# Moving each unit's weighing behind the next unit's scores, putting the maximum first on VectorE, and dividing the end of the program anew

### What does this kernel compute?

```python
def ref(q, k, v, wq, wk, wv, wo, gamma, beta, mask):      # q = x, k = v = ctx
    qs = (q @ wq).reshape(Bq, Lq, H, HD).transpose(0, 2, 1, 3)
    ks_ = (k @ wk).reshape(Bq, Lk, H, HD).transpose(0, 2, 1, 3)
    vs = (v @ wv).reshape(Bq, Lk, H, HD).transpose(0, 2, 1, 3)
    scores = jnp.einsum('bhqd,bhkd->bhqk', qs, ks_) / jnp.sqrt(jnp.float32(HD))
    scores = jnp.where(mask[:, None, :, :], -jnp.inf, scores)
    attn_w = jax.nn.softmax(scores, axis=-1)
    attn = jnp.einsum('bhqk,bhkd->bhqd', attn_w, vs)
    attn = attn.transpose(0, 2, 1, 3).reshape(Bq, Lq, H * HD)
    out = attn @ wo + q
    mu = jnp.mean(out, axis=-1, keepdims=True)
    var = jnp.mean((out - mu) ** 2, axis=-1, keepdims=True)
    return (out - mu) / jnp.sqrt(var + EPS) * gamma + beta
```

### Which lines change?

On TensorE `weigh(u - 1)` now stands behind `take_max_off(u)`; only the last two units' stand where each unit's stood. ScalarE and VectorE follow: `guess_recip(u - 1)` comes behind `exps(u)`, the copy of v behind the copy of the maxima, and `reduce_max` ahead of every other work of a unit. Tile 4 goes from VectorE to ScalarE and GpSimd. Tile 5 (`in_psum`) gets its residual by a matmul with the identity into PSUM, in place of an addition on VectorE; its last step on GpSimd comes behind the power of the last two tiles, and its store is issued last.

```diff
--- before.py
+++ after.py
@@ -34,7 +34,7 @@
     PIECES = B // PB
     UNITS = B * NG
     TILES = B * QT
-    LATE = [TILES - 2 * QT, *range(TILES - QT, TILES)]
+    LATE = list(range(TILES - QT, TILES))
     EARLY = [n for n in range(TILES) if n not in LATE]
     LAST = TILES - QT
     WARM = 6
@@ -137,8 +137,12 @@
                 return sc[:, t, 0:D]
             return (p_a if (b, t) == (B - 2, 1) else p_b)[:, 0:D]
 
+        def in_psum(b, t):
+
+            return b * QT + t > LAST - 2
+
         def z_of(b, t):
-            return out_bank(b, t) if b == B - 1 else z[b % 2][:, t, :]
+            return out_bank(b, t) if in_psum(b, t) else z[b % 2][:, t, :]
 
         s_xT = [sem(f"s_xT{b}") for b in range(B)]
         s_x = [sem(f"s_x{b}") for b in range(B)]
@@ -219,7 +223,7 @@
             for b in range(1, B):
                 load_x(b)
 
-            for n in range(TILES):
+            for n in [*range(LAST - 1), *LATE, LAST - 1]:
                 b, t = divmod(n, QT)
                 if n in EARLY:
                     sp.wait_ge(s_y_early, EARLY.index(n) + 1)
@@ -298,16 +302,15 @@
             pool.tensor_scalar(one_block[:, :], worst[:, :], 0.0, None, ALU.is_le).then_inc(s_one_block, 1)
 
             for n in range(LAST):
-                if n in LATE:
+                power(*divmod(n, QT))
+                if 0 < n < LAST - 1:
                     affine_of(*divmod(n - 1, QT))
-                power(*divmod(n, QT))
-                if n and n not in LATE and n - 1 in EARLY:
-                    affine_of(*divmod(n - 1, QT))
-            affine_of(*divmod(EARLY[-1], QT))
+            affine_of(*divmod(LAST - 2, QT))
 
             pool.wait_ge(s_var, TILES)
             pool.tensor_tensor(rstd[1][:, :], var_eps[1][:, :], neg_half[:, :].to_broadcast([P, QT]),
                                ALU.pow).then_inc(s_rstd, QT)
+            affine_of(*divmod(LAST - 1, QT))
 
             def rest():
                 for n in range(1, TILES + 1):
@@ -380,17 +383,21 @@
             take_max_rows(0)
             for u in range(UNITS):
                 exps(u)
+                if 0 < u < UNITS - 1:
+                    guess_recip(u - 1)
                 if u + 2 < UNITS:
                     take_q(u + 2)
+                for b, t in OUT_AT.get(u - 1, []):
+                    normalise(b, t)
+                if u + 1 < UNITS:
+                    take_max_rows(u + 1)
                 if u in V_AT:
                     take_v(V_AT[u])
-                if u + 1 < UNITS:
-                    take_max_rows(u + 1)
-                for b, t in OUT_AT.get(u - 1, []):
-                    if b * QT + t in EARLY:
-                        normalise(b, t)
-                guess_recip(u)
-            normalise(*divmod(EARLY[-1], QT))
+                if u == UNITS - 2:
+                    guess_recip(u)
+            guess_recip(UNITS - 1)
+            for b, t in OUT_AT[UNITS - 1]:
+                normalise(b, t)
 
             def rest():
                 for b in range(B):
@@ -488,12 +495,14 @@
             def residual(b, t):
                 m, n = b % 2, b * QT + t + 1
                 dve.wait_ge(s_out_mm, n)
-                dve.wait_ge(s_x[b], 16)
+                if not in_psum(b, t):
+                    dve.wait_ge(s_x[b], 16)
                 if b >= 2:
                     dve.wait_ge(s_normal, n - 2 * QT)
-                dve.tensor_tensor(z[m][:, t, :], out_bank(b, t), x_in[b][:, t, :], ALU.add).then_inc(s_z, 1)
-                dve.wait_ge(s_z, n)
-                dve.bn_stats(stats[m][:, t, :], z[m][:, t, :]).then_inc(s_stats, 1)
+                if not in_psum(b, t):
+                    dve.tensor_tensor(z[m][:, t, :], out_bank(b, t), x_in[b][:, t, :], ALU.add).then_inc(s_z, 1)
+                    dve.wait_ge(s_z, n)
+                dve.bn_stats(stats[m][:, t, :], z_of(b, t)).then_inc(s_stats, 1)
                 dve.wait_ge(s_stats, n)
                 dve.bn_aggr(moments[m][:, t, :], stats[m][:, t, :]).then_inc(s_moments, 1)
                 dve.wait_ge(s_moments, n)
@@ -544,25 +553,23 @@
                                          ALU.mult).then_inc(s_other, 1)
 
             spread_k(0, 0)
+            reduce_max(0)
             spread_k(0, 1)
-            reduce_max(0)
             for u in range(UNITS):
+                if u + 1 < UNITS:
+                    reduce_max(u + 1)
                 for b, t in OUT_AT.get(u - 1, []):
                     residual(b, t)
-                if u + 1 < UNITS:
-                    reduce_max(u + 1)
+                if u:
+                    quotients(u - 1)
                 if u in K_AT:
                     for g in range(NG):
                         spread_k(K_AT[u], g)
-                if u >= 1:
-                    quotients(u - 1)
                 if u == 2:
                     look()
             for b, t in OUT_AT[UNITS - 1]:
                 residual(b, t)
-            centre(*divmod(LATE[0], QT))
             quotients(UNITS - 1, QT)
-            scale(*divmod(LATE[0], QT))
             last_moments()
             for t in range(QT):
                 centre(B - 1, t)
@@ -734,9 +741,12 @@
                 else:
                     pe.wait_ge(s_z, n)
                 pe.wait_ge(s_attn, (b + 1) * NG)
+                if in_psum(b, t):
+                    pe.wait_ge(s_x[b], 16)
+                    pe.matmul(out_bank(b, t), ident[:, :], x_in[b][:, t, :], start=True, stop=False)
                 for g in range(NG):
                     last = pe.matmul(out_bank(b, t), attn[b % 2][:, g, t * P:(t + 1) * P], wo_sb[:, g, :],
-                                     start=(g == 0), stop=(g == NG - 1))
+                                     start=(g == 0 and not in_psum(b, t)), stop=(g == NG - 1))
                 last.then_inc(s_out_mm, 1)
 
             def last_out_project():
@@ -765,6 +775,8 @@
                 if u + 1 < UNITS:
                     max_scores(u + 1)
                 take_max_off(u)
+                if 0 < u < UNITS - 1:
+                    weigh(u - 1)
                 if u + 2 < UNITS:
                     project_q(u + 2)
                 if u in V_AT:
@@ -776,9 +788,11 @@
                         project_k(K_AT[u], g)
                 for b, t in OUT_AT.get(u, []):
                     out_project(b, t)
-                weigh(u)
+                if u == UNITS - 2:
+                    weigh(u)
                 if u + 1 < UNITS:
                     turn_max(u + 1)
+            weigh(UNITS - 1)
             last_out_project()
 
             def rest():
```

### What does the profiler show before the change?

One profiled execution on the slowest core, in us unless ns is written; L12 is line 12 of the kernel. 1 busy time (PEld: TensorE's weight loads), 2 busy tenths in 40 slices (PEclk: granted clock), 3 DMA queues, 4 the chain that ended last, 5 costly groups with the idle time before them and its releaser, 6 DMA issues.

```text
span 61.0 us, 1343 instructions; the slowest of 8 cores (58.6 to 61.0 us)
## 1 busy us (share of the span) xinstructions
PE 47.5 (78%) x472; PEld 33.3 (55%) x472; DVE 36.7 (60%) x99; ACT 27.8 (46%) x63; POOL 15.5 (25%) x38
## 2 busy tenths in 40 slices
PE   2999979698399999999999999998799993500000
PEld 2787947484268768568578478484366572200000
DVE  1250139444005699998976965986976999883000
ACT  2700020448548548988458459469179443000000
POOL 4830000000000000003003018408508885760000
PEclk9999999999999999999999999999999999995555
DMA  0778899998960000000000000020020022223120
GB/s 0 195 222 96 249 322 327 315 157 164 332 230 5 0 0 0 0 11 0 0 0 0 5 11 5 1 85 0 0 86 0 11 86 86 85 90 93 23 86 5
DMA packets 4043, 5.16 MB, mean 85 GB/s; under 512 B 576, under 2 KB 2624, under 8 KB 4032
## 3 DMA queue, kind: packets, MB, share of 16 engines
q1 hardware_dynamic: 3888, 4.98, 29.3%
q10 hardware_dynamic: 144, 0.03, 0.3%
HBM read 3.97 MB, written 1.05 MB: 82 GB/s over the span
## 4 chain that ended last, share of the span: by engine, by line
PE 53%; DMA 10%; DVE 9%; ACT 7%; issue 6%; SPq 3%; DVEq 1%; POOLq 1%; POOL 0%
PE p_w L722 12%; PE p_a L650 10%; DMA wk_sb<-wk 10%; PE sc L690 6%; PE sc L677 5%; PE p_a L708 5%; PE p_b L738 4%; PE p_b L662 3%; ACT probs L359 2%; ACT y L375 2%; ACT v_pair L337 2%; PE p_b L650 2%; PE p_b L639 1%; DVE stats L496 1%; DVE stats L510 1%
## 5 line engine op out<-in xcount | busy, mean ns | idle before, releaser
L467 DVE TENSOR_REDUCE neg_max<-sc 128x8 f32<-128x512 f32 x16 | 10.7, 689 | 9.0 <-PE sc L698 8.5
L359 ACT ACTIVATE probs<-sc,mask_bias 128x512 f32<-128x512 f32 x16 | 10.6, 682 | 1.8 <-PE sc L698 0.8
L650 PE MATMUL p_a<-xT,wq_sb 128*128 128x256 f32 x28 | 7.8, 401 | 0.0
L346 ACT ACTIVATE max_rows<-p_a 128x256 fp32r<-128x256 f32 x8 | 3.1, 384 | 10.0 <-PE p_a L708 10.0
L722 PE MATMUL p_w<-probs,ones_pair 128*32 128x256 f32 x64 | 5.1, 390 | 2.0 <-ACT v_pair L337 1.2
L296 POOL CROSS_LANE_REDUCE worst<-other 128x1 f32<-128x7 f32 x1 | 0.3, 326 | 24.1 <-DVE other L543 24.1
L632 PE MATMUL sc<-zeros 128*128 128x256 f32 x12 | 5.5, 648 | 1.2 <-DVE zeros L421 1.2
L273 POOL TENSOR_TENSOR rstd<-var_eps,neg_half 128x1 f32<-128x1 f32 x6 | 3.3, 550 | 11.7 <-DVE var_eps L504 11.5
L690 PE MATMUL sc<-q_sb,k_diag 32*128 32x256 f32 x64 | 5.7, 426 | 0.0
L650 PEld LDWEIGHTS p_a<-xT,wq_sb 128*128 128x128 f32 x28 | 4.8, 189 | 1.1
L738 PE MATMUL p_b<-wo_sb,attn 128*128 128x256 f32 x20 | 5.3, 389 | 0.0
(11 more groups left out here) (72 smaller groups left out, 73.7 us busy)
## 6 DMA issues: line engine op xcount, KB each, us to landing
xT<-x_t SPq DMA_DIRECT2D x4, 256.0 KB, 6.1
x_in<-x SPq DMA_DIRECT2D x4, 256.0 KB, 8.5
out<-y SPq DMA_DIRECT2D x8, 128.0 KB, 2.2
cT<-ctx_t SPq DMA_DIRECT2D x2, 128.0 KB, 4.2
wk_sb<-wk SPq DMA_DIRECT2D x2, 128.0 KB, 4.6
wq_sb<-wq SPq DMA_DIRECT2D x2, 128.0 KB, 4.9
wv_sb<-wv SPq DMA_DIRECT2D x1, 256.0 KB, 5.9
wo_sb<-wo SPq DMA_DIRECT2D x1, 256.0 KB, 7.1
```

The lines of the kernel that those rows point to most:

```text
L359: act.activation(probs[u % 2][:, half * 2:half * 2 + 2, :], sc[:, half * 2:half * 2 + 2, 0:S], ACT.Exp, scale=SCALE, bias=mask_bias[:, b:b ...
L467: dve.tensor_reduce(neg_max[u % 2][:, :, :].rearrange("p t (j i) -> p j t i", j=PG)[:, 2 * half:2 * half + 2, :, 0:2], sc[:, 2 * half:2 * ...
L650: last = pe.matmul((p_b if u == 1 else p_a)[:, 0:S], wq_sb[g][:, t, :], xT[b][:, t, :], start=(t == 0), stop=(t == DT - 1))
```

### How long did it take before?

| what | value |
|---|---|
| median of 3 runs | 62.31 us (62.16 to 62.7) |
| profiled execution, its own time | 62.84 us |
| its span, slowest core | 61.0 us (58.6 to 61.0 on the eight) |
| TensorE matmuls (PE) busy | 47.5 us, 78% |
| VectorE (DVE) busy | 36.7 us, 60% |
| ScalarE (ACT) busy | 27.8 us, 46% |
| GpSimd (POOL) busy | 15.5 us, 25% |
| TensorE in the chain that ended last | 53% of the span |

### Did it help?

Run time went up by 2.9%.

The changed kernel takes 64.58 us (median of 10 runs, 64.01 to 65.4) against 62.55 us for the kernel before (62.16 to 63.22): a ratio of 1.0291, 95% interval 1.0243 to 1.0339. It is slower by 2.9%: 2.0 us by the medians, 1.8 us by the ratio. The ratios come from the undisturbed executions alone and the medians from all of them, so the two can differ by some tenths of a us. The profiled execution of the changed kernel took 64.74 us, with a span of 62.9 us on its slowest core (before: 61.0 us).

A forecast was written before the change was run, and what follows sets the result against it. TensorE was taken to set the pace from unit 1 to 6, VectorE to bound the end, with gains only at the two ends. 1.9 - 0.3 - 0.6 = 1.0 us earlier gave 61.3 us, range 60.4 to 62.2 us.

The forecast's parts named there:

- the step that failed first: TensorE, units 1 to 6: runs without a gap and sets the pace, so a new order is worth nothing by itself.
- The start: TensorE, unit 1: turning of the maxima begins about 15.0 us, 2.3 us earlier; weighing still waits 0.4 us; net 1.9 us.
- The last quotients: VectorE near the end: without one residual addition and tile 4's two steps, they start near 49 us, not 50.34 us.
- The end: Behind the last power: GpSimd's two steps on tile 5 take 1.44 us against VectorE's 0.88 us; 0.6 us given back.
- a late power: Last tiles' power on GpSimd: its backlog delays the power by perhaps 0.3 us.
- The rival that was named: GpSimd, finishing tiles 3, 4, 5 alone, reaches the last power 2 us late: 63.0 us; slower by over 1%, chance 0.09.

### Why was the prediction wrong?

Forecast were 61.3 us, a gain of 1 us out of a start that is 1.9 us shorter and an end that gives back 0.9. Measured were 64.58 us against 62.55, a loss of 2.0 us (1.8 us by the ratio 1.0291). The forecast failed at two steps: it put the price of the new orders in the middle at nothing, and it made the end too cheap.

The measured kernels side by side. The last three columns are counted, on one core, from unit 0's `take_max_off` (TensorE taking the maxima off its scores): to the same step of unit 7, to the start of VectorE's last quotients, and to the end of VectorE's last y. Over the eight cores of a kernel they differ by at most 0.04 us, except on one core of the third kernel. The old end is the one of before: tile 4 ends on VectorE, which also does tile 5's addition. The fifth and the sixth kernel were measured later than the others; each ratio is to the kernel before as it was measured beside them.

| kernel | median us | ratio to before | unit 7 | last quotients | last y |
|---|---|---|---|---|---|
| before | 62.55 | 1 | 32.33 | 37.67 | 42.78 |
| changed | 64.58 | 1.0291 | 33.44 | 38.12 | 44.61 |
| changed, ScalarE copies the maxima ahead of the normalisation | 63.66 | 1.0171 | 31.77 | 36.45 | 43.53 |
| changed, VectorE does the residual ahead of the next maximum | 62.78 | 1.0015 | 31.11 | 35.79 | 42.83 |
| changed, VectorE does the residual ahead of the next maximum, with the old end | 61.90 | 0.9952 | 31.11 | 36.17 | 42.51 |
| changed, VectorE does the residual ahead of the next maximum, GpSimd's two steps on tile 5 cut to one column | 61.88 | 0.9933 | 31.12 | 35.80 | 41.99 |
| before, with the new end alone | 63.65 | 1.0136 | 32.33 | 37.01 | 43.86 |
| changed, with the old end | 64.13 | 1.0176 | 33.43 | 38.56 | 44.15 |

**The main cause.** VectorE's maximum was put ahead of the residual of the finished tile. On ScalarE the normalisation was put ahead of the copy of the next maxima. Together the two close a ring: the maximum, the residual, GpSimd's power (the reciprocal root of the variance) and shift, ScalarE's normalisation, the copy of the next maxima behind it, `take_max_off`, the next maximum. The ring takes 5.22 to 5.24 us in each of the last three units, where a unit took 4.50, 4.50 and 4.02 us before. Cut at ScalarE (the copy ahead of the normalisation), the first two of them took 4.4 us and the kernel 63.66 us; cut at VectorE (the residual ahead of the maximum again), all three took 4.3 to 4.6 us and the kernel 62.78 us. That one exchange gives back 1.8 of the 2.0 us, and the last y comes 1.78 us earlier.

**"From unit 1 to unit 6 TensorE runs without a gap and sets the pace, so a new order there is worth nothing by itself": this is the step that failed first.** Its price was put at nothing, and it was 1.8 us. That TensorE was full was true of the kernel before (4.50 us busy of 4.50). But a full engine bounds a unit from below, and says nothing of how near the other chains of waits are. The prediction followed TensorE's order and asked only whether its work still fitted. It didn't follow ScalarE's and VectorE's in-order programs once around a unit. The numbers were in the trace of before: the maximum 1.3 us, the residual up to the variance 1.4 us, power and shift 0.9 us, the normalisation 0.6 us and the copy 0.4 us, with the matmuls between them over 4.5 us as soon as they stand in one line.

**A second price of the same order**, not foreseen either: the output projection of tile 3 waits 0.89 us for the addition that frees its PSUM bank, as the addition too stands behind the maximum. This is most of the difference between the two cuts (63.66 and 62.78 us; 0.70 us by the last y): only with the residual ahead of the maximum does the gap vanish.

**The start was right.** Forecast was that the turning of unit 1's maxima begins at about 15.0 us and that the weighing then waits some 0.4 us for v; the trace has 14.86 and 0.27 us:

```profile
14.86 0.41 PE L715 MATMUL p_a<-ident,neg_max 128*128 128x128 f32 x2
...
16.75 0.64 PE L729 MATMUL p_w<-probs,ones_pair 128*32 128x256 f32 x8 [0.27 <-ACT v_pair L340]
```

Unit 3 is reached 2.1 us earlier, where a net 1.9 us was forecast. From unit 3 to unit 4, 0.56 us of it is lost (5.06 us in place of 4.50), which the forecast didn't have. There the trace shows VectorE's maximum behind the check of the mask until 26.53 us, the second half of ScalarE's exponentials 0.69 us idle for it, and TensorE's turning 0.52 us idle for the copy of the queries, which now stands behind the guess of the reciprocal. That these orders are the cause is read from the trace alone and not shown by a run. The 5.06 us stand in every kernel with the new orders and not in the kernel before with the new end alone (4.50 us), and no run took them away.

**The last quotients** were forecast near 49 us in place of 50.34, a lead of 1.3 us. Counted from unit 0's mark they started 0.45 us later than before, as the ring had used up the lead. With the residual ahead of the maximum again they started 1.9 us earlier than before, so without the ring that term would have been met and more.

**The end was mis-sized: the second step that failed.** The prediction let GpSimd's two steps on tile 5, 1.44 us, run past VectorE's 0.88 us, for a loss of 0.6, and 0.3 us for a late power. It counted the steps as if they were independent. They aren't: beside GpSimd's steps VectorE's two last y take 1.73 us in place of 0.88. From the last quotients to the last y it is 6.49 us against 5.11, a loss of 1.38 us in place of 0.9, although VectorE had been relieved. It is made up of 0.85 us in the last two y steps, 0.33 us in the variance step (0.54 us against 0.21) and 0.21 us in the last two steps of the quotients (0.70 us against 0.49), all of them beside GpSimd's work. With GpSimd's two steps on tile 5 cut to one column, VectorE's y were back at 0.88 us, the last y came 0.84 us earlier and the kernel took 61.88 us in place of 62.78 (0.5 us less by the ratios).

With the ring cut, the late power is added to that. VectorE then waits 0.95 us for it, 0.75 us more than the 0.20 us of before, and the same stretch takes 7.04 us, a loss of 1.93 us. This takes back the whole lead of 1.9 us, and is the reason why the kernel without the ring took 62.78 us and was no faster than before: even with the first step right, the forecast of 61.3 us would have missed by 1.5 us. What the new end costs depends on what stands ahead of it: by the last y 1.1 us on the kernel before, 0.5 us beside the ring and 0.3 us with the ring cut, where the old end has GpSimd late too (0.94 us).

The page "SBUF — State Buffer" of the Trainium skill, section "Who interferes with whom", says that a VectorE instruction with two SBUF inputs contends with a GpSimd instruction that reads SBUF, and that the later one is blocked until the other is through. The traces agree: in the changed kernel VectorE's y<-y,rstd,affine_sb, with both tensors in SBUF, took 0.87 and 0.94 us beside GpSimd's y steps, in place of 0.48 us, and each ended 0.28 us behind the GpSimd step that had started ahead of it. The two y<-sc,moments,affine_sb, with one tensor in PSUM, were not held up: they took 0.86 us together in the kernel before, and 0.88 us with the new end alone, where a GpSimd y step ran beside them (they started at 52.91 us, and it ran from 52.89 to 53.62 us).

**The rival that was named**, a slower kernel, had the right side and the wrong mechanism. It let GpSimd come 2 us late to the last power. In the changed kernel VectorE waits only 0.20 us for it; GpSimd's backlog shows only when the ring is cut (0.95 us), since the ring hides it.

### What carries over to other kernels?

Before an operation is moved in one engine's program, write down the ring of one iteration: for each engine what stands in front of what, and which of those waits for another engine. If a side branch (here the layer normalisation of a finished tile) stands in front of the main chain's next step on two engines in a row, its whole length can enter the period, though no engine is full; put side branches behind the step that the next iteration waits for, or start them so early that they are done by then, as the kernel with the residual ahead of the maximum does. And work that is moved to GpSimd to end beside VectorE has to be priced with both running.

### What did the runs show of the hardware that was not expected?

Even tiny VectorE steps are held up by GpSimd. The variance step (var_eps) on 2 elements per partition took 0.17 us where it had started 0.10 us ahead of a GpSimd y step (52.79 against 52.89 us, new end alone). It took 0.54 us in the changed kernel, where a GpSimd y step of 0.72 us had started at 53.73 and ended at 54.45 us: it began at 53.94 and ended at 54.48, 0.03 us behind. In the kernel before it took 0.21 us, from 53.38 to 53.59 us, and ended 0.03 us behind a GpSimd y step too (52.84 us + 0.72). The 0.54 us were also seen with GpSimd's last steps cut, as the step on tile 4 was still beside it there. The changed kernel, all the y operations of the last tiles (duration ns min/median/max, first and last start):

```profile
L532 DVE SCALAR_TENSOR_TENSOR y<-sc,moments,affine_sb x2: 468/470/471, 54.4 to 54.8; 128x256 f32<-128x256 f32 x2
L539 DVE SCALAR_TENSOR_TENSOR y<-y,rstd,affine_sb x2: 867/904/941, 55.5 to 56.2; 128x256 f32<-128x256 f32 x2
```

The second one ends at 57.18 us, 0.28 us behind GpSimd's second step on tile 5 (56.12 us + 0.78). GpSimd pays too: in the changed kernel its shift on one element per partition took 0.39 us beside the last step of VectorE's quotients (39.42 us), and 0.19 us at 50.02 us, where VectorE had no such step.
